# A selective scan with gated output: one ring for steps and decays, tanh gates, the bf16 split on TensorE, and the second y part in the gate's bank

### Which function is being tuned?

```python
xn = layernorm(x)                                   # over the last axis
B, C, db = split(xn @ Wx, [128, 256])               # N, N and H columns
delta = softplus(db[..., :, None] + B[..., None, :])
# scan over the sequence, for each head h and state n:
hst = exp(delta_t * A) * hst + delta_t * delta_t
y = einsum('blhn,bln->blh', hs, C)
s = ((y per head + xn * Dp per head) * sigmoid(xn @ Wg + bg)) @ Wo
scale = mean(abs(Wf)); w = clip(round(Wf / (scale + 1e-10)), -1, 1) * scale
out = x + s * silu(xn @ w.T + bf)
```

### What was edited?

- `d_sb` (8 slots) and `a_sb` (6 slots) become one ring `da` of 16 slots. Softplus writes a slot, the square reads it, and Exp overwrites it in place after the square. Softplus waits for the scan 16 units back.
- GpSimd squares units 1 and 6 of a group (1, 4 and 6 in groups 1 to 4) in place of three; in group 0 VectorE squares four units.
- The gates use Tanh(x/2) in place of Softplus and Exp; the halves are folded into VectorE's operations.
- The bf16 split: VectorE copies the PSUM tile to bf16, TensorE subtracts the copy in PSUM (`take`), twice over; before, ScalarE copied and VectorE subtracted.
- The normalisation moves from VectorE to ScalarE (Identity with bias and scale), six steps ahead rather than five. TensorE computes the projection of a segment once and ScalarE copies it into the second z buffer; before, TensorE computed it for both.
- A group's second y part goes to the bank that the gate uses (`m12[:, 1]`), right behind the first part.
- In the tail ScalarE spreads y over the heads' columns (`ys_last`); at the start TensorE runs 16 matmuls on ones. The order of setup and loads is changed to fit.

The core of the diff:

```diff
-    DECAYS = 6
-    POOL_SQUARES = (0, 3, 7)
+    SLOTS = 2 * HG
     LASTG = GROUPS - 1
     RING = 10
+    EARLY = STEPS + 2
...
-        d_sb = sb("d_sb", [P, HG, SEG])
-        a_sb = sb("a_sb", [P, DECAYS, SEG])
+        da = sb("da", [P, SLOTS, SEG])
...
+        def on_pool(G):
+            return (0, 4) if G == 0 else (1, 4, 6) if G <= STEPS else (1, 6)
+
+        def on_dve(G):
+            return (1, 2, 3, 5) if G == 0 else ()
...
-                square(HG * G + late, HG * G + 1)
+                if G >= 5:
+                    pool.wait_ge(h_ready, HG * G + 2)
+                    e_out(G - 5)
                 if G + 1 < GROUPS:
-                    square(HG * (G + 1) + first, HG * G + 3)
-                    square(HG * (G + 1) + middle, HG * G + 4)
-                if G + 5 < GROUPS:
-                    p_rstd(G + 5)
-                if G >= 5:
-                    pool.wait_ge(h_ready, HG * G + 7)
-                    e_out(G - 5)
+                    square(U + 1, HG * G + 3)
+                if G + 6 < GROUPS:
+                    p_rstd(G + 6)
+                if G + 1 < GROUPS:
+                    square(U + 4, HG * G + 5)
+                    square(U + 6, HG * G + 7)
...
-                if U >= HG:
-                    act.wait_ge(a_ready, U - HG + 1)
-                    if U % HG in POOL_SQUARES:
-                        act.wait_ge(b_pool, pool_squares(U - HG))
-                nc.scalar.activation(d_sb[:, U % HG, :], z_ps[:, U % 2, :], ACT.Softplus).then_inc(d_ready, 1)
+                if U >= SLOTS:
+                    act.wait_ge(h_ready, U - SLOTS + 1)
+                nc.scalar.activation(da[:, U % SLOTS, :], z_ps[:, U % 2, :], ACT.Softplus).then_inc(d_ready, 1)
 
             def square(U):
                 G, j = U // HG, U % HG
+                if j in on_pool(G) or j in on_dve(G):
+                    return
                 act.wait_ge(d_ready, U + 1)
                 if G >= 2:
                     act.wait_ge(y_ready, PARTS * (G - 1))
                     act.wait_ge(carry_done, carries(G - 2))
-                nc.scalar.activation(hs[:, G % 2, j, :], d_sb[:, j, :], ACT.Square).then_inc(b_act, 1)
+                nc.scalar.activation(hs[:, G % 2, j, :], da[:, U % SLOTS, :], ACT.Square).then_inc(b_act, 1)
 
             def decay(U):
+                G, j, h = U // HG, U % HG, U % H
                 act.wait_ge(d_ready, U + 1)
-                if U >= DECAYS:
-                    act.wait_ge(h_ready, U - DECAYS + 1)
-                h = U % H
-                nc.scalar.activation(a_sb[:, U % DECAYS, :], d_sb[:, U % HG, :], ACT.Exp, scale=a_t[:, h:h + 1]
+                if j in on_pool(G):
+                    act.wait_ge(b_pool, pool_squares(U))
+                elif j in on_dve(G):
+                    act.wait_ge(b_dve, dve_squares(U))
+                else:
+                    act.wait_ge(b_act, act_squares(U))
+                nc.scalar.activation(da[:, U % SLOTS, :], da[:, U % SLOTS, :], ACT.Exp, scale=a_t[:, h:h + 1]
...
+            def base_copy(s, c):
+                act.wait_ge(base_ready, 2 * s + c + 1)
+                act.wait_ge(d_ready, H * s)
+                nc.scalar.activation(z_ps[:, 1, 512 * c:512 * c + 512], z_ps[:, 0, 512 * c:512 * c + 512], ACT.Copy
+                                     ).then_inc(base_copied, 1)
+
+            def p_norm(T):
+                q = T % STEPS
+                act.wait_ge(shift_done, T - EARLY + 1)
+                act.wait_ge(xt_ready, T)
+                for t in range(TT):
+                    ins = nc.scalar.activation(xn[:, t, :], xp[:, T % 2, t, :], ACT.Identity, bias=shift[:, q, t:t + 1],
+                                               scale=rstd[:, q, t:t + 1])
+                ins.then_inc(xn_done, 1)
...
+            def e_tanh(T):
                 act.wait_ge(ffn_ready, T + 1)
                 act.wait_ge(gate_ready, T + 1)
                 if T > 0:
                     act.wait_ge(yfull_done, T)
-                nc.scalar.activation(sg[:, :, :], m12[:, :, :], ACT.Softplus, scale=-1.0).then_inc(sp_done, 1)
-
-            def e_sigmoid(T):
-                act.wait_ge(sp_done, T + 1)
-                nc.scalar.activation(sg[:, :, :], sg[:, :, :], ACT.Exp, scale=-1.0).then_inc(sg_done, 1)
-
-            def l_softplus_ffn(i):
+                nc.scalar.activation(sg[:, :, :], m12[:, :, :], ACT.Tanh, scale=0.5).then_inc(sg_done, 1)
...
+                if G + 1 < GROUPS:
+                    nc.scalar.preload_act_table_set("softplus")
+                    for j in range(HG):
                         softplus(U + j)
-                    if j == 1 and Te >= 0:
-                        e_softplus(Te)
-                    if j == 4 and i >= 0:
-                        l_softplus_ffn(i)
-                    if j == 6 and i >= 0:
-                        l_softplus_gate(i)
-                nc.scalar.preload_act_table_set("exp_and_others")
+                    nc.scalar.preload_act_table_set("exp_and_others")
+                if EARLY <= Tc < GROUPS:
+                    p_c(Tc)
+                if i >= 0:
+                    l_tanh_ffn(i)
+                if G + 1 < GROUPS:
+                    square(U)
+                    square(U + 1)
+                    decay(U)
+                    square(U + 2)
+                    decay(U + 1)
                 if Te >= 0:
-                    e_sigmoid(Te)
-                if i >= 0:
-                    l_sigmoid(i)
-                if G == 0:
-                    p_mid(STEPS)
-                if G == 1:
-                    act.wait_ge(setup_pe, 3)
-                    nc.scalar.activation(wfn[:, :, :], m0[:, :].rearrange("p (a o) -> p a o", a=2), ACT.Copy
-                                         ).then_inc(setup_a, 1)
-                if more:
-                    decay(U)
-                    square(U + 1)
-                    if Tn < GROUPS:
-                        p_xnt(Tn)
-                    decay(U + 1)
-                    square(U + 2)
+                    e_tanh(Te)
+                if G + 1 < GROUPS:
+                    square(U + 3)
                     decay(U + 2)
+                if Tx < GROUPS:
+                    p_norm(Tx)
+                if G + 1 < GROUPS:
                     square(U + 4)
                     decay(U + 3)
                     square(U + 5)
                     decay(U + 4)
                     square(U + 6)
                     decay(U + 5)
+                if Tx < GROUPS:
+                    p_xnt(Tx)
+                if G + 1 < GROUPS:
+                    square(U + 7)
+                    decay(U + 6)
+                    decay(U + 7)
+                if i >= 0:
+                    l_tanh_gate(i)
+                if (G + 2) % STEPS == 0 and G + 2 < GROUPS:
+                    base_copy((G + 2) // STEPS, 0)
+                    base_copy((G + 2) // STEPS, 1)
...
+            for i in range(STEPS):
+                act.wait_ge(y_done, PARTS * LASTG + i // 2 + 1)
+                s = SEGS - 1
+                nc.scalar.activation(ys_last[i].rearrange("p (t h e) -> p t h e", t=TT, h=H),
+                                     y_tok[:, TT * i:TT * i + TT, H * (s % 2):H * (s % 2) + H, None]
+                                     .to_broadcast([P, TT, H, DM // H]), ACT.Copy).then_inc(ys_ready, 1)
...
+            def db_copy(T, proj):
+                return nc.vector.tensor_copy(dsp[:, T // STEPS % 2, cols_of(T)], proj[0:K3, 0:STEP])
+
+            def p_hi(T, proj=m12[:, 0, :]):
+                dve.wait_ge(proj_ready, T + 1)
+                if T >= 2 * STEPS:
+                    dve.wait_ge(z_ready, H * (T // STEPS - 1))
+                db_copy(T, proj).then_inc(hi_done, 1)
+
+            def p_mid(T, proj=m12[:, 0, :]):
+                dve.wait_ge(less_ready, 2 * T + 1)
+                db_copy(T, proj).then_inc(mid_done, 1)
+
+            def p_low(T, proj=m12[:, 0, :]):
+                dve.wait_ge(less_ready, 2 * T + 2)
+                db_copy(T, proj).then_inc(split_done, 1)
...
+                        y_mask(PARTS * (G - 1) + j // 2, (y_ps[:, :], m12[:, 1, :])[j // 2])
+                    if Te >= 1 and j == 0:
+                        e_prod(Te - 1)
...
+                    if chain and j == 1:
+                        p_hi(Tn)
+                    if chain and j == 2:
+                        p_mid(Tn)
+                    if Tx < GROUPS and j == 2:
+                        p_stats(Tx)
+                    if Tx < GROUPS and j == 3:
+                        p_vpe(Tx)
+                    if chain and j == 3:
+                        p_low(Tn)
...
-                if 0 < Y:
-                    pe.wait_ge(y_masked, Y if Y < PARTS * LASTG else PARTS * LASTG)
+                if PARTS <= Y:
+                    pe.wait_ge(y_masked, Y - 1 if Y < PARTS * LASTG else PARTS * LASTG)
...
+            def take(T, part, proj=m12[:, 0, :]):
+                pe.wait_ge((hi_done, mid_done)[part], T + 1)
```

(227 more changed lines are left out.)

453 lines of the change are left out of this document (182 added, 271 removed).

### What did one profiled run look like?

One profiled execution on the slowest core, in us unless ns is written; L12 is line 12 of the kernel. 1 busy time (PEld: TensorE's weight loads), 2 busy tenths in 40 slices (PEclk: granted clock), 3 DMA queues, 4 the chain that ended last, 5 costly groups with the idle time before them and its releaser, 6 DMA issues.

```text
span 551.7 us, 8290 instructions
## 1 busy us (share of the span) xinstructions
PE 414.4 (75%) x3211; PEld 244.2 (44%) x3211; DVE 449.1 (81%) x419; ACT 441.9 (80%) x482; POOL 184.3 (33%) x111
## 2 busy tenths in 40 slices
PE   3927656647767778879896778889897586879786
PEld 2504231404243444546272544546273454546466
DVE  5473489696978989897979989898998697979874
ACT  4399989888888989888798989897796979888400
POOL 2121314264453424241524445271424031212012
PEclk9977585757858896959787886969787899896979
DMA  5010000000000001001010100001010100101022
GB/s 170 33 57 2 19 1 0 20 0 21 2 20 1 19 2 39 20 19 40 1 59 0 51 8 19 21 0 40 0 39 1 39 2 7 34 0 40 0 97 95
DMA packets 14435, 14.34 MB, mean 26 GB/s; under 512 B 886, under 2 KB 14396, under 8 KB 14396
## 3 DMA queue, kind: packets, MB, share of 16 engines
q1 hardware_dynamic: 13424, 12.97, 7.4%
q10 hardware_dynamic: 972, 0.84, 0.5%
HBM read 9.62 MB, written 4.19 MB: 25 GB/s over the span
## 4 chain that ended last, share of the span: by engine, by line
PE 30%; ACT 26%; DVE 19%; issue 14%; POOL 9%; DMA 1%; ACTq 1%; DVEq 0%; SPq 0%; POOLq 0%
DVE hs L616 13%; ACT a_sb L339 8%; ACT hs L332 6%; POOL hs L266 6%; ACT d_sb L324 5%; PE y_ps L755 4%; PE z_ps L727 4%; PE z_ps L731 4%; PE m L792 3%; PE m L784 3%; PE m L826 2%; PE m L770 2%; POOL rstd L273 2%; DVE y_tok L601 1%; PE m L815 1%
## 5 line engine op out<-in xcount | busy, mean ns | idle before, releaser
L266 POOL TENSOR_TENSOR hs<-d_sb 128x1024 f32<-128x1024 f32 x48 | 121.7, 2540 | 208.5 <-ACT d_sb L324 143.4
L616 DVE TENSOR_TENSOR_SCAN hs<-a_sb,carry,hs 128x1024 f32<-128x1024 f32 x64 | 167.6, 2619 | 0.0
L339 ACT ACTIVATE a_sb<-d_sb,a_t 128x1024 f32<-128x1024 f32 x128 | 145.2, 1140 | 23.5 <-DVE hs L616 23.4
L731 PE MATMUL z_ps<-dsp,sel 96*128 96x512 bf16 x256 | 106.8, 536 | 70.6 <-ACT d_sb L324 69.9
L616 DVE TENSOR_TENSOR_SCAN hs<-a_sb,hs 128x1024 f32<-128x1024 f32 x64 | 155.1, 2437 | 3.3 <-ACT a_sb L339 3.1
L324 ACT ACTIVATE d_sb<-z_ps 128x1024 f32<-128x1024 f32 x128 | 124.5, 1028 | 16.8 <-PE z_ps L731 16.5
L332 ACT ACTIVATE hs<-d_sb 128x1024 f32<-128x1024 f32 x80 | 83.4, 1045 | 0.0
L731 PEld LDWEIGHTS z_ps<-dsp,sel 96*128 96x128 bf16 x256 | 16.9, 105 | 148.0 <-ACT d_sb L324 143.1
L755 PE MATMUL y_ps<-hs,c_seg 128*32 128x128 f32 x1984 | 66.1, 290 | 12.5 <-DVE hs L616 9.1
L755 PEld LDWEIGHTS y_ps<-hs,c_seg 128*32 128x32 f32 x1984 | 56.5, 116 | 22.3 <-DVE hs L616 13.1
L279 POOL TENSOR_TENSOR xe<-xe,prod 128x512 f32<-128x512 f32 x12 | 15.3, 1272 | 90.0 <-DVE hs L616 79.3
(11 more groups left out here) (118 smaller groups left out, 498.6 us busy)
## 6 DMA issues: line engine op xcount, KB each, us to landing
xp<-L_attn_x SPq DMA_DIRECT2D x14, 256.0 KB, 2.6
xe<-L_attn_x SPq DMA_DIRECT2D x14, 256.0 KB, 2.6
out<-xe SPq DMA_DIRECT2D x12, 256.0 KB, 2.1
hs<-L_attn_x SPq DMA_DIRECT2D x1, 1024.0 KB, 6.4
out<-hs SPq DMA_DIRECT2D x4, 256.0 KB, 2.1
wx<-L_attn_Wx SPq DMA_DIRECT2D x1, 288.0 KB, 6.1
yy<-L_ffn_weight ACTq DMA_DIRECT2D x1, 256.0 KB, 6.6
wgn<-L_attn_Wg ACTq DMA_DIRECT2D x1, 256.0 KB, 7.0
```

What stands on the lines that cost most here:

```text
L266: nc.gpsimd.tensor_tensor(hs[:, G % 2, j, :], d_sb[:, j, :], d_sb[:, j, :], ALU.mult).then_inc(b_pool, 1)
L339: nc.scalar.activation(a_sb[:, U % DECAYS, :], d_sb[:, U % HG, :], ACT.Exp, scale=a_t[:, h:h + 1]).then_inc(a_ready, 1)
L616: nc.vector.tensor_tensor_scan(hs[:, G % 2, j, :], a_sb[:, U % DECAYS, :], hs[:, G % 2, j, :], start, ALU.mult, ALU.add).then_inc(h_ready, 1)
L731: return nc.tensor.matmul(z_ps[:, U % 2, 512 * c:512 * c + 512], sel[0:K3, U % H, :], dsp[:, U // H % 2, 512 * c:512 * c + 512], start=Fal ...
```

### How long did it take before?

| what | value |
| --- | --- |
| time, median of 3 runs | 554.84 us (554.81 to 561.96) |
| profiled execution, its own time | 553.53 us |
| its span | 551.7 us |
| VectorE (DVE) busy | 449.1 us, 81% |
| ScalarE (ACT) busy | 441.9 us, 80% |
| TensorE (PE) busy | 414.4 us, 75% |
| GpSimd (POOL) busy | 184.3 us, 33% |
| chain that ended last, by engine | PE 30%, ACT 26%, DVE 19%, issue 14%, POOL 9% |
| mean granted TensorE clock | 0.81 |

### Did it help?

Change in run time: -6.3%.

The changed kernel takes 518.45 us (median of 4 runs, 517.56 to 522.81) against 554.83 us: a ratio of 0.9372, 95% interval 0.9315 to 0.9428. The span of the profiled execution falls from 551.7 to 517.5 us. The kernel before took about 552 to 555 us in most executions and about 561 us in the others, so the ratios printed here, which are taken from fast runs, can differ from the quotient of two medians by about a per cent.

What follows compares the result with a forecast made beforehand. VectorE and ScalarE together were taken to bound the steady part, the rest being hand-offs. Savings of 27 us (groups), 10 (group 0) and 4 (tail) took the span from 551.7 to 511, 512 us as timed, range 490 to 538.

Steps and rivals of the forecast that it cites:

- Busy time hardly moves, the gain comes from waiting: Steady groups: VectorE's work 26.4 to about 26.0 us a group, ScalarE's 25.9 to about 26.1, so waiting must shrink.
- A group takes 27.8 us: Steady part: eight units take 27.8 us instead of 29.6, 1.8 us less in each of 15 groups, 27 us.
- The ring lets ScalarE run up to two groups, 16 units, ahead: Steady groups: the 16-slot ring lets Softplus and decays run up to two groups ahead; no size of its own.
- The second y part no longer waits for the first mask: Steady groups: the second y part starts without waiting for the first part's mask; no size of its own.
- The residual no longer waits behind ScalarE: Steady groups: the residual stops waiting behind ScalarE, whose copy VectorE awaited 22.7 us over the run before.
- Group 0 gives 10 us, by squares on VectorE and earlier scans: Group 0, sparse from 20 to 60 us: squares on VectorE and earlier scans should save some 10 us.
- The tail gives 4 us, as ScalarE takes four copies of y from VectorE: Tail: ScalarE taking the four y copies should save about 4 us.
- TensorE's order could cost 2 us a group: Sign if slower: split matmuls between z matmuls and y awaiting the gates' bank stall 2 us more per group, about 585 us.

### Why was the prediction right, and where its steps failed?

The forecast was 512 us in a range of 490 to 538; the changed kernel took 518.45. The main cause of the gain is that ScalarE no longer stops. In groups 2 to 14, where the whole gain lies (399.46 to 361.55 us), its idle time fell from 50.45 to 21.48 us and its work only from 349.01 to 340.07. Holding each decay to six slots again, with all else changed, brought back 35.0 us of ScalarE's waiting for scans and took the time from 518.45 to 563.35 us, while VectorE's work in those groups stayed at 328.60 us (331.45 with the change); holding it to eight left 519.19 us. The slots pay only together with the rest of the change, the new order of the queues above all. Eight slots alone in the kernel before gave 550.56 us of 554.11: ScalarE then waited 23.2 us for the transposed tokens, 9.5 before. With the copy of these tokens moved later too it took 548.65 us of 555.13: VectorE's wait for TensorE's y parts grew to 35.2 us, and ScalarE stood 13.1 us for VectorE's residual in the split.

One rival, a faster TensorE, is narrowed but not closed: no run held its clock still. In the same groups TensorE's busy time fell by 34.4 us and its granted clock rose from 0.82 to 0.88; with six slots it was 0.81 again. What such a difference is worth can be seen between executions of one kernel: with eight slots two executions at a mean clock of 0.851 took 516.84 and 517.01 us, two at 0.823 and 0.826 took 521.59 and 521.36. With six slots the clock was 0.79 to 0.81, not much further down, and the time 44 us longer. And with the second y part back in the first part's bank the clock in these groups was 0.90 and TensorE busy only 272.12 us, yet the kernel took 522.68 us.

- **Busy time hardly moves, the gain comes from waiting.** Right in kind: of the 37.9 us, 29.0 are ScalarE's idle time. Both engines' work was forecast as nearly unchanged, and both did somewhat less: VectorE went from 26.8 us a group (347.85/13) to 25.5 (331.45/13), where 26.4 to 26.0 was forecast, and ScalarE from 26.8 to 26.2, where 25.9 to 26.1 was. VectorE's copy that spreads y fell from 1.45 to 0.40 us, which was overlooked; ScalarE's normalisation took 2 x 0.59 us where 0.8 was put down. The gain does not need VectorE's lighter work: with a third square on GpSimd in every group VectorE was busy 346.96 us and ScalarE 332.22, and the kernel took 519.69 us.
- **A group takes 27.8 us.** Measured over groups 2 to 14: 361.55/13 is 27.8. But the gain was put at 1.8 us a group, from a stretch of 126 us in which the kernel before took 29.6; over groups 2 to 14 it took 30.7, so the gain there was 2.9 us a group. The term was mis-sized by its base. It was also applied to fifteen groups, 27 us in all, and the first and the last of these did not gain: group 1 became 4.0 us longer and group 15 1.4. From the first scan of group 1 to the last scan the gain was 32.5 us (455.15 to 422.66).
- **The ring lets ScalarE run up to two groups, 16 units, ahead.** It does not go that far. Counted in the timelines, a decay starts with at most eight not yet scanned, itself included (six before), a Softplus with at most thirteen (twelve before). What the decays use is eight slots, two more than before.
- **The second y part no longer waits for the first mask.** It gave little: over the run of the kernel before, VectorE's masks of second parts waited 1.2 us in all, those of first parts 24.9. With the one bank again the changed kernel took 522.68 us, which its interval hardly parts from 518.45.
- **The residual no longer waits behind ScalarE.** It held: VectorE's 11.5 us of waiting there in groups 2 to 14 became 3.2 us for the projection. Putting two of the split's copies back on ScalarE cost 7.5 us by the medians (525.99), about 3 against an execution of the changed kernel at a like clock (522.81).
- **Group 0 gives 10 us, by squares on VectorE and earlier scans.** This step failed: it gave 3.3 us (group 1 starts at 69.83 after 73.14). Group 0 itself shrank by 6.4 us (40.53 to 34.11), but the scans do not start earlier: the first one starts 3.1 us later (35.72 after 32.61), with VectorE's new squares and its sum over the weights ahead of it. Group 1, 4.0 us longer (33.03 after 29.05), with set-up work and a wait of 3.96 us for the first y part in it, then used up what had been won.
- **The tail gives 4 us, as ScalarE takes four copies of y from VectorE.** This step failed too: the tail got 1.6 us longer (23.41 to 25.01). The four copies there took 0.52 us each before, so that 2.1 us were to be had, half of the term, and a later start of the last y parts cost more. The timeline of the changed kernel's tail (start, us; idle before and its releaser) shows where:

```profile
490.14 2.35 DVE L623 TENSOR_TENSOR_SCAN hs<-da,carry,hs 128x1024 f32<-128x1024 f32 x1
...
492.11 1.99 PE L885 MATMUL m<-wo,yy 128*128 128x256 f32 x8
...
493.94 1.03 PE L857 MATMUL z_ps<-xnt,dp_diag 128*128 128x256 f32 x4
...
494.80 1.89 PE L857 MATMUL m<-xnt,dp_diag 128*128 128x256 f32 x8
...
496.53 1.50 PE L902 MATMUL z_ps<-cst 128*128 128x128 f32 x12
497.96 1.96 PE L809 MATMUL y_ps<-hs,c_seg 128*32 128x128 f32 x64
```

The last scan ends at 492.49, and the y parts of the last group start at 497.96, behind other matmuls; in the kernel before they started 0.1 us after the last scan (528.35 after 528.29). The last of these matmuls, 1.5 us of them (L902, new with the change), multiply the identity with itself, and nothing reads their result. TensorE's granted clock was then 1.00, and the two y parts took 3.7 us; before it was 0.62, and they took 5.8.

- **TensorE's order could cost 2 us a group.** It did not: VectorE's wait for y in groups 2 to 14 fell from 21.7 to 12.8 us, and the split added 3.2.

The forecast of 41 us came near the 34.2 us of span partly by luck: 32.5 us came from the fifteen groups where 27 were forecast, and 3.3 and -1.6 us from group 0 and the tail where 10 and 4 were. What stays open is how the gain divides among the parts of the new order: only the split's copies (3 to 8 us) and the y bank (about 4) were taken back alone; the tanh gates, the earlier normalisation and TensorE's order of y ahead of the projections were not.

### What carries over to other kernels?

When two engines with in-order queues are each busy for nearly nine tenths, look for the stops that each causes the other, and expect that removing one only lengthens the next: buffer depth and the order of the queue that is to use it have to change together. Size a gain per group from the whole steady part, not from one stretch of it, and size the start and the tail from their own rows: the same copy took 2.05 us in one stage and 0.4 us in another. A run that undoes one part in the new kernel and a run that adds it to the old one answer different questions; here the same two slots were worth some 44 us in the one and 1 to 13 us in the other.

### What did the hardware show?

A 128x512 copy on VectorE took 0.40 us, and 2.05 us in seven of the twelve groups of the kernel before in which it ran. In all seven it ended 0.28 us behind a square of GpSimd that had begun before it: one ran from 363.06 to 365.11 us, while GpSimd squared two tiles from 356.42 to 364.83. With a third square on GpSimd in every group of the changed kernel the copy took 1.85, 1.32 and 1.00 us in three groups, and each time ended 0.28 us behind the square. So the end of the square set its length: it waited, and did not run at part speed beside GpSimd. GpSimd paid too: most of its squares took 1.89 us, the longest, beside the scans, 4.58.

The Trainium skill ("SBUF — State Buffer", section "Who interferes with whom") says that copies and casts on VectorE can enter a mode that takes the port pair shared with GpSimd, and that whichever issues first holds it for its whole instruction while the other fully blocks. By that rule the copy has to end shortly after GpSimd's square, whatever its own length; the traces agree, with 0.28 us each time. They do not agree for another instruction of GpSimd: in the changed kernel its 128x2 pow was under way around six of the copies, from 173.53 to 179.10 us around the one at 175.96, and these took 0.39 to 0.40 us, though by the profile the pow had started first.
